# A decoder layer on eight cores: key and value products of the first and the own chunks in plain fp32

## What was changed

Keys and values of chunk 0 and of the two own chunks are plain fp32 products of the mixed tokens with the unsplit weights, which are loaded straight into buffers of their own (`w_first`) instead of through the staging buffers; chunks 1 and 2 keep the three split products, with high and low weight parts made later. For chunk 0 the statistics and the scales are taken per tile of 128 tokens, and the mixing reads the transposed tokens from PSUM, so that no scaled copy (`hT`) is made. In the cross-attention the layernorm goes tile by tile, one context product stands behind the transposes, and two pieces of work on weights stand later on VectorE.

```diff
+PLAIN = (0, PRE, PRE + 1)
+
+
+def split_before(c):
+
+    return 2 * KT * len([i for i in range(c) if i not in PLAIN])
...
+    mx_first, _ = fixed("tm_mx_first", [P, 2 * KT * CH], F32, xh0)
+    mx_last, _ = fixed("tm_mx_last", [P, 2 * KT * CH], F32, xh0)
...
-    stream = [("w", K), ("w", V), ("m", 0), ("w", KEY0)]
+    stream = [("m", 0), ("w", KEY0)]
...
+    w_first = [fixed(f"tm_w_first{i}", [P, KT, D], F32, ring0 + slot * SLOT + PANEL * 4)[0]
+               for i, slot in enumerate((R, O))]
...
-    LN_GROUPS = [(0, 3), (3, 4)]
+    LN_GROUPS = [(0, 1), (1, 2), (2, 3), (3, 4)]
...
             load_x(0)
+            for i, n in enumerate((K, V)):
+                sp.dma_start(w_first[i][:, :, :], source[n]).then_inc(first_in[i], 16)
+            load_x(1)
+            sp.dma_start(real[:, :], t["real"]).then_inc(real_in, 16)
+            load_x(2)
             load_raw(0)
             load_raw(1)
-            load_x(1)
-            sp.dma_start(real[:, :], t["real"]).then_inc(real_in, 16)
-            load_raw(2)
-            load_x(2)
-            load_raw(3)
             sp.dma_start(w_recept[:, :, :], source[R]).then_inc(recept_in, 16)
             load_x(3)
-            load_raw(4)
+            load_raw(2)
             sp.dma_start(w_out[:, :, :], source[O]).then_inc(wout_in, 16)
             load_x(4)
...
+            def tm_first_scales():
+
+                for i in range(KT):
+                    pool.wait_ge(first_var, 2 * i + 2)
+                    ins = g.tensor_tensor(sc[:, 2, i:i + 1], sc[:, 4, i:i + 1], half[:, 0:1], ALU.pow)
+                    if i % 2 == 0:
+                        link.mark(ins)
+                        link.settle()
+                        ins = g.tensor_tensor(sc[:, 3, i:i + 1], sc[:, 2, i:i + 1], sc[:, 5, i:i + 1], ALU.mult)
+                    ins.then_inc(first_scale, 1)
...
             layernorm_scales(0, LN_GROUPS, xa_stats, Chain(pool, xa_scales))
-            quantised(0)
             pool.wait_ge(bo_in, 16)
-            pool.wait_ge(xa_norm_done, TT)
+            pool.wait_ge(xa_lo_done, KT)
             for tt in range(TT):
                 g.tensor_tensor(xt[:, 1 + tt, :], xt[:, 1 + tt, :], bo[:, :], ALU.add).then_inc(bo_done, 1)
+            quantised(0)
...
+            def first_high(i):
+                act.wait_ge(first_in[i], 16)
+                s.activation(w_hi[i][:, :, :], w_first[i][:, :, :], ACT.Copy).then_inc(hi_done, 1)
...
+            def tm_first_parts():
+
+                act.wait_ge(tables_done, 5)
+                for n in range(2 * KT):
+                    if n < KT:
+                        act.wait_ge(T_done, n + 1)
+                    else:
+
+                        act.wait_ge(mx_done, n - KT + 1)
+                    tm_part(0, n)
...
             tm_normalise(0)
-            weight_high(K)
-            tm_transposed(0)
-            tm_highs(0, 0)
-            weight_high(V)
-            tm_parts(0)
-            tm_highs(0, 1)
-            tm_normalise(1)
+            tm_first_parts()
+            first_high(0)
             mags = iter(range(MAGS_TM))
             for c in range(PRE):
                 if c:
                     tm_highs(c, 1)
                 tm_exponentials(c, 0)
                 tm_exponentials(c, 1)
+                if c == 0:
+                    first_high(1)
+                    tm_normalise(1)
                 tm_transposed(c + 1)
                 tm_parts(c + 1)
-                tm_normalise(c + 2)
+                if c:
+                    tm_normalise(c + 2)
                 tm_exponentials(c, 2)
                 if c == 1:
                     weight_high(KEY0)
                 tm_exponentials(c, 3)
-                tm_highs(c + 1, 0)
+                if c + 1 < PRE:
+                    tm_highs(c + 1, 0)
+                if c == 0:
+                    tm_normalise(c + 2)
                 magnitudes(next(mags))
             c = PRE
-            tm_highs(c, 1)
             tm_exponentials(c, 0)
             tm_exponentials(c, 1)
             tm_transposed(c + 1)
@@ -839,12 +890,10 @@
             tm_receptance(c, 1)
             tm_exponentials(c, 2)
             tm_exponentials(c, 3)
-            tm_highs(c + 1, 0)
             tm_receptance(c, 2)
...
+            dve.wait_ge(tables_done, 4)
+            v.tensor_tensor(before_gain[:, :, :], rest[:, 0:2, :],
+                            vec[:, LNW:LNW + 1, :].broadcast_to([P, 2, KT]), ALU.mult).then_inc(tables_done, 1)
             stat = Chain(dve, stats)
+
+            def tm_first_statistics(i):
+                dve.wait_ge(x0_in[i], 16)
+                stat.mark(v.bn_stats(st[:, i, :], xi[:, 0, i, :]))
+                stat.settle()
+                stat.mark(v.bn_aggr(mv[:, i, :], st[:, i, :]))
+                stat.settle()
+                v.tensor_scalar(sc[:, 4, i:i + 1], mv[:, i, 1:2], 1.0 + EPS_RMS, EPS_RMS * EPS_LN, ALU.mult,
+                                ALU.add).then_inc(first_var, 1)
+                v.tensor_scalar(sc[:, 5, i:i + 1], mv[:, i, 0:1], -1.0, None, ALU.mult).then_inc(first_var, 1)
+
+            def tm_first_normalise(i):
+                dve.wait_ge(first_scale, i + 1)
+                v.tensor_scalar(xi[:, 0, i, :], xi[:, 0, i, :], mv[:, i, 0:1], sc[:, 2, i:i + 1], ALU.subtract,
+                                ALU.mult).then_inc(first_hp, 1)
...
+            def first_low(i):
+                dve.wait_ge(hi_done, i + 1)
+                v.tensor_tensor(w_lo[i][:, :, :], w_first[i][:, :, :], w_hi[i][:, :, :].bitcast(F32),
+                                ALU.subtract).then_inc(lo_done, 1)
+
+            def tm_first_mix(n):
+
+                i, k = n // KT, n % KT
+                dve.wait_ge(part_done, n + 1)
+                a = mx_part(0, n)[:, 1:CH]
+                v.scalar_tensor_tensor(out=a, in0=tm_pT(0, k)[:, 0:CH - 1], scalar=before_gain[:, i, k:k + 1], in1=a,
+                                       op0=ALU.mult, op1=ALU.add).then_inc(mx_done, 1)
+
+            def tm_first_edge():
+
+                for b, ks in ((0, slice(0, 2)), (6, slice(2, 4))):
+                    v.tensor_tensor(hT[:, ks, 0], ps[:, b:b + 2, CH - 1], vec[:, LNW, ks],
+                                    ALU.mult).then_inc(edge_done, 1)
...
-            tm_statistics(0)
+            dve.wait_ge(setup, 1)
+            tm_first_statistics(0)
+            tm_first_statistics(1)
+            tm_first_statistics(2)
+            tm_first_normalise(1)
+            tm_first_statistics(3)
+            tm_first_normalise(3)
+            dve.wait_ge(tables_done, 5)
+            for n in range(2 * KT):
+                tm_first_mix(n)
+            tm_first_edge()
+            tm_statistics(1)
+            first_low(0)
             tm_fade(0)
-            dve.wait_ge(setup, 2)
-            dve.wait_ge(tables_done, 4)
-
-            dve.wait_ge(scale_done, 1)
-            for i in range(1, KT, 2):
-                v.tensor_scalar(xi[:, 0, i, :], xi[:, 0, i, :], sc[:, 2, i:i + 1], sc[:, 3, i:i + 1], ALU.mult,
-                                ALU.add).then_inc(hp_done, 1)
-            weight_low(K)
-            tm_mix(0, range(KT))
-            tm_lows(0, 0)
-            tm_statistics(1)
-            weight_low(V)
-            tm_mix(0, range(KT, SPLITS[0]))
-            tm_lows(0, 1)
-            dve.wait_ge(real_in, 16)
             tm_fade(1)
             tm_chunk_decay(0)
-            tm_statistics(2)
+            first_low(1)
+            dve.wait_ge(real_in, 16)
             tm_recurrence(0, 0)
             tm_fade(2)
             tm_fade(3)
             tm_chunk_decay(1)
-            tm_mix(1, range(SPLITS[1]))
+            tm_mix(1, range(KT))
+            tm_statistics(2)
+            tm_mix(1, range(KT, SPLITS[1]))
             tm_lows(1, 0)
             for c in range(1, PRE):
                 tm_recurrence(c - 1, 1)
@@ -1236,17 +1320,15 @@
                 tm_recurrence(c, 0)
                 if c == 1:
                     weight_low(KEY0)
-                tm_lows(c + 1, 0)
+                if c + 1 < PRE:
+                    tm_lows(c + 1, 0)
             c = PRE
             tm_recurrence(c - 1, 1)
-            tm_lows(c, 1)
             tm_mix(c + 1, range(KT))
             tm_recurrence(c, 0)
             tm_mix(c + 1, range(KT, SPLITS[c + 1]))
-            tm_lows(c + 1, 0)
             tm_recurrence(c, 1)
-            tm_lows(c + 1, 1)
             tm_reciprocals(c, 0)
...
-            weight_low(O0)
...
-            quantise_up(0)
-            quantise_clamp(0)
+            dve.wait_ge(xa_norm_done, TT)
+            weight_low(O0)
             for k in range(KT):
                 dve.wait_ge(xa_hi_done, k + 1)
                 v.tensor_tensor(xa_lo[:, k, :], xa_pT[k], xa_hi[:, k, :].bitcast(F32),
                                 ALU.subtract).then_inc(xa_lo_done, 1)
             weight_low(O1)
+            quantise_up(0)
+            quantise_clamp(0)
...
+            def tm_first_transposes():
+
+                for i in range(KT):
```

(99 more changed lines are left out.)

## What the kernel has to compute

```python
h = rmsnorm(layernorm(x), ln1_w); sh = shift(h)          # shift: the token before
xk = h * time_mix_k + sh * (1 - time_mix_k)
xv = h * time_mix_v + sh * (1 - time_mix_v)
xr = h * time_mix_r + sh * (1 - time_mix_r)
k = xk @ W_key; v = xv @ W_value; r = sigmoid(xr @ W_recept)
# scan: out = (a + exp(u + k) v) / (b + exp(u + k)); a = ew a + exp(k) v; b = ew b + exp(k)
x = x + (r * wkv) @ W_out                                 # inside its block
# then the channel mix: x + sigmoid(xr @ W_recept2) * (square(relu(xk @ W_key2)) @ W_value2)
# then x + cross_attention(layernorm(x), context)
# then x + bitlinear ffn(layernorm(x)): weights ternary by their mean magnitude, tokens int8 by row
```

## The kernel as it stood

| | |
|---|---|
| median of 3 runs | 434.52 us (434.14 to 436.93) |
| the profiled execution's own time | 434.59 us |
| its span | 432.6 us on the slowest core (425.4 to 432.6 over the cores) |
| TensorE (PE) busy | 385.7 us, 89% of the span |
| VectorE (DVE) | 318.6 us, 74% |
| ScalarE (ACT) | 243.7 us, 56% |
| GpSimd (POOL) | 125.5 us, 29% |
| chain that ended last | PE 44%, DVE 18%, POOL 13%, ACT 10%, issue 9%, DMA 4% |

### One profiled run, no edit

How to read it: one execution, slowest core, us unless ns; L and a number is a source line. 1 busy time by engine, 2 the same in 40 slices (tenths; PEclk the granted TensorE clock), 3 DMA queues, 4 the chain that set the end, 5 groups by cost and what they waited for, 6 DMA issues and landing times.

```text
span 432.6 us, 5296 instructions; the slowest of 8 cores (425.4 to 432.6 us)
## 1 busy us (share of the span) xinstructions
PE 385.7 (89%) x1868; PEld 285.5 (66%) x1874; DVE 318.6 (74%) x553; ACT 243.7 (56%) x456; POOL 125.5 (29%) x142
## 2 busy tenths in 40 slices
PE   0389998999979999899999999978997789999995
PEld 0367886889969646678888878836784347744542
DVE  4698997986999995894939165475698882768662
ACT  1867986667733413956535075235665982536661
POOL 2153035040112225000040000056498871523110
PEclk9988998999998889998999989999998888999999
DMA  7776180603000850744560998321436562000001
GB/s 184 259 194 176 40 237 25 194 2 97 2 1 0 247 193 0 212 158 142 159 228 12 298 309 297 107 96 58 138 98 198 190 199 93 2 0 2 24 24 48
DMA packets 26728, 53.49 MB, mean 124 GB/s; under 512 B 1232, under 2 KB 1616, under 8 KB 26704
## 3 DMA queue, kind: packets, MB, share of 16 engines
q1 hardware_dynamic: 26704, 53.18, 40.2%
HBM read 52.12 MB, written 1.05 MB: 123 GB/s over the span
## 4 chain that ended last, share of the span: by engine, by line
PE 44%; DVE 18%; POOL 13%; ACT 10%; issue 9%; DMA 4%; SPq 0%; POOLq 0%; DVEq 0%; ACTq 0%
PE ps L1791 7%; PE ps L1721 5%; POOL xa_E L685 5%; PE ps L1905 4%; PE ps L1600 4%; PE ps L1595 3%; PE ps L1596 3%; DVE tm_mx L1084 3%; DMA raw<-in_w_down 3%; PE ps L1645 3%; PE ps L1849 3%; PE ps L1766 3%; PE ps L1725 2%; PE ps L1632 2%; POOL ff_wu L670 2%
## 5 line engine op out<-in xcount | busy, mean ns | idle before, releaser
L1595 PE MATMUL ps<-tm_x_hi,w_hi 128*128 128x512 f32 (+2 forms) x160 | 58.0, 375 | 6.8 <-ACT tm_x_hi L781 4.9
L1596 PE MATMUL ps<-tm_x_hi,w_lo 128*128 128x512 f32 (+2 forms) x160 | 56.7, 366 | 0.0
L1074 DVE TENSOR_TENSOR w_lo<-raw,w_hi 128x2048 fp32r<-128x2048 f32 x15 | 34.6, 2305 | 10.7 <-ACT w_hi L730 10.7
L1600 PE MATMUL ps<-tm_x_lo,w_hi 128*128 128x512 f32 (+2 forms) x160 | 39.6, 370 | 2.6 <-DVE tm_x_lo L1091 2.6
L1595 PEld LDWEIGHTS ps<-tm_x_hi,w_hi 128*128 128x128 f32 x160 | 31.9, 199 | 13.4 <-issue 5.7
L730 ACT ACTIVATE w_hi<-raw 128x2048 fp32r<-128x2048 f32 x15 | 28.6, 1916 | 14.8 <-DMA raw<-in_w_recept 5.5
L1596 PEld LDWEIGHTS ps<-tm_x_hi,w_lo 128*128 128x128 f32 x160 | 32.1, 201 | 4.4
L1600 PEld LDWEIGHTS ps<-tm_x_lo,w_hi 128*128 128x128 f32 x160 | 29.0, 203 | 8.1 <-DVE tm_x_lo L1091 3.1
L806 ACT ACTIVATE raw<-raw 128x2048 f32<-128x2048 f32 x12 | 23.0, 1915 | 15.0 <-DMA raw<-in_w_down 15.0
L1084 DVE SCALAR_TENSOR_TENSOR tm_mx<-tm_hT,rest,tm_mx 128x512 f32<-128x512 f32 (+2 forms) x47 | 27.1, 630 | 4.2 <-ACT tm_mx L766 4.2
L685 POOL TENSOR_TENSOR xa_E<-xa_E,sm 128x512 f32<-128x512 f32 x16 | 25.1, 1579 | 13.9 <-DVE sm L1407 13.9
(11 more groups left out here) (229 smaller groups left out, 989.0 us busy)
## 6 DMA issues: line engine op xcount, KB each, us to landing
raw<-in_w_gate SPq DMA_DIRECT2D x8, 1024.0 KB, 7.4
raw<-in_w_up SPq DMA_DIRECT2D x8, 1024.0 KB, 6.5
raw<-in_w_down SPq DMA_DIRECT2D x8, 1024.0 KB, 7.4
raw<-in_w_key SPq DMA_DIRECT2D x5, 1024.0 KB, 8.8
raw<-in_w_value SPq DMA_DIRECT2D x5, 1024.0 KB, 10.2
tm_xi<-in_x SPq DMA_DIRECT2D x2, 1024.0 KB, 12.0
raw<-in_w_q SPq DMA_DIRECT2D x2, 1024.0 KB, 8.2
raw<-in_w_o SPq DMA_DIRECT2D x2, 1024.0 KB, 6.9
```

The costliest lines, as they stand in the source:

```text
L1074: v.tensor_tensor(w_lo[n % RING][:, :, :], raw[home[i]][:, :, :], w_hi[n % RING][:, :, :].bitcast(F32), ALU.subtract).then_inc(lo_done, 1)
L1595: mm(out[:, 0:N[c]], w_hi[i][:, k, cols], xh[k], start=k == 0, stop=False)
L1596: mm(out[:, 0:N[c]], w_lo[i][:, k, cols], xh[k], start=False, stop=False)
L1600: ins = mm(out[:, 0:N[c]], w_hi[i][:, k, cols], xl[k], start=False, stop=k == KT - 1)
```

## Expected

TensorE was taken to pace the time mix where the change acts. Terms +7.2 +6.4 -5.7 -4.6 -3.3 summed to 0.0 us; leaning a little lower, it predicted 433 us, between 427 and 440.

## Timing with the edit

Change in run time: -1.5%.

The changed kernel takes 428.01 us (427.35 to 428.10 over four executions) against 434.33 us of the kernel before beside it: a ratio of 0.985 with an interval of 0.981 to 0.989, 6.3 us faster. The forecast was 433, between 427 and 440. Measured again later, beside other runs of the kernel before, it took 426.54 us against 433.89.

The account below looks back on a forecast made before the run.

Parts of the forecast that it names:

- a leaning: Whole kernel: vanished idle time may spare TensorE stretches of reduced granted clock, so slightly below the sum; no size given.
- Chunk 0's plain blocks cost 7.2 us: Time mix, chunk 0: eight blocks of four plain products at 3.7 us instead of 2.8 split, +7.2 us.
- The own chunks' blocks cost 6.4 us: Time mix, two own chunks: sixteen plain blocks at 1.8 us instead of 1.41 split, +6.4 us.
- Chunk 0 starts 5.7 us sooner: Kernel start: without hT copies and split, statistics per tile, the first key product comes near 15.3 us, -5.7 us.
- Stalls around the first two chunks shrink by 2 us: Time mix, first two chunks, when VectorE is full: about 2 us less TensorE stalls, part of the -4.6 us.
- The 2.6 us stall on a low part goes: Time mix: the 2.6 us TensorE waited for a low part disappear, part of the -4.6 us.
- The cross-attention's reordering brings 3.3 us: Cross-attention: weight work moves later and half the context product fills TensorE's wait for normalised tokens, -3.3 us.
- The strongest counter-case: Chunk 1: VectorE's order stalls TensorE, head start lost, plain products paid fully, about 440 us; slower by over 1%: 0.22.

Follow-up runs that it names:

- the split kernel: The changed kernel with keys and values of both own chunks split in three products again, chunk 0 still plain: 429.38 us, ratio 0.989.
- the plain one: The changed kernel with the cross-attention's start back in its old order, its own chunks plain: 427.17 us, ratio 0.984.

## Afterwards

### Why the prediction came out as it did

The range held the time, the centre did not: 433 was forecast, 428.0 measured (6.3 us faster, ratio 0.985). The terms of the forecast summed to zero, and several were mis-sized, most of them on the same side. By stretches of TensorE's path, as means of the cores in the profiled executions, the forecast's terms stand against what was measured. "Clock shortfall" is the length of a stretch times what the granted clock lacked of full speed: the most that the lower clock can have cost there (all rounded).

| stretch, us | forecast | measured | clock shortfall, before and changed |
|---|---|---|---|
| start to the first product | -5.7 | -6.8 | |
| to chunk 3 | +7.2 - 2.0 | +3.4 | 2.3, 1.1 |
| own chunks, to the first output product | +6.4 - 2.6 | -0.4 | 3.4, 1.6 |
| to the last value product of the channel mix | 0 | -2.5 | 5.8, 2.2 |
| to the first query product | -3.3 | -2.3 | 0.6, 0.9 |
| to the end | 0 | +1.3 | 3.8, 6.6 |
| sum | 0.0 | -7.3 | 15.9, 12.3 |

- **Main cause.** The time-mix part brings the gain. With the cross-attention's order put back it took 427.2 us alone, a ratio of 0.984: the whole measured gain. In it TensorE starts 6.8 us sooner, which is more than the 5.0 us that chunk 0's plain blocks cost; and in the own chunks a 3.3 us stall on a low part goes, which together with a higher granted clock outweighs 5.1 us of dearer blocks. The cross-attention's reordering alone, in the kernel before, took 429.6 us, a ratio of 0.991. The two overlap: together they end at 0.984 to 0.985. On top of the time-mix part the reordering adds 1.8 us over the mean of the cores (422.9 to 421.1, on different chips), at the slowest core 0.6.
- **The granted clock had no term in the sum, only a leaning.** On each chip the shortfall was smaller in every compared execution of every changed kernel than in any of the kernel before, so it is no chance of one profile. As a mean of the cores the shortfall was 11.5 to 14.0 us in the kernel before, against 6.7 to 8.3 with the time-mix part alone and 9.0 to 10.3 with the reordering alone, on the same chip; on another it was 12.4 to 16.3 before and 9.4 to 10.9 with the whole change. That is up to some 4 us of the changed kernel's 8.3 us in the core mean there (429.4 to 421.1). How much of it lay on the path, no run tells.
- **"Chunk 0's plain blocks cost 7.2 us" was too much.** A block of 512 tokens takes 3.43 us, not 3.7: the 5.54 us from which I took a product's 0.92 run up to the modelled end of the last of six products, and the last two records of twelve stood in a stretch with a granted clock of 0.81 (core 4, 285.47 to 286.50 us). Against 2.80 us split, eight blocks cost 5.0 us. The Trainium skill, FP8 and Floating Point Precision, TensorE Precision Notes, gives true fp32 "4 passes through PE array". The trace fits: a plain product takes 0.86 us, 0.21 us a pass if there are four, and each of the split block's twelve products 2.80 / 12 = 0.23 us, so that four passes cost less than 4/3 of three.
- **"The own chunks' blocks cost 6.4 us" was a little too much.** 1.74 us against 1.42, times 16, is 5.1. Where chunk 3 was split, chunk 4 began at 117.3 to 117.5 us; where it was plain, at 120.3 to 120.4. The 1.92 us that the forecast read for a plain block of 258 tokens came from blocks of 256 tokens, the first of which began at reduced clock (0.52 in the first 0.6 us, core 4).
- **"Chunk 0 starts 5.7 us sooner": it was 6.8** (20.8 to 14.0 us). The head start is what pays for chunk 0's plain products. Holding it back by 5.2 us, with all products as they are, cost 3.4 us in the mean of the cores (430.0 us for the slowest).
- **"Stalls around the first two chunks shrink by 2 us" failed.** From the first key product to chunk 3 TensorE waited 3.7 us before and 3.9 after (means of the cores). The waits on VectorE and on high parts shrank, but 2.6 to 2.8 us are now spent on chunk 1's normalised tokens, against 0.5. Their load behind two megabytes of weights is the smaller part of it: VectorE waited for it 0.9 to 1.2 us. Four small GpSimd steps for the scales took 6.6 us beside VectorE making the weights' low parts, where the same steps took 1.65 us for another chunk in the kernel before. No run takes the two apart.
- **The head start shrank from 6.8 to 3.4 us at chunk 3** because of the plain blocks' 5.0 us, and the stalls' 0.2; 1.1 us less clock shortfall works against them, and 0.7 us are left unexplained.
- **"The 2.6 us stall on a low part goes" was right and under-sized.** It was 3.3 us as a mean of the cores. With the own chunks split again it came back at 3.7, and beside it the granted clock fell to 0.83 in that stretch on core 1, against 1.00 with plain products. From chunk 4's first product to the first output product the split kernel took 25.4 us and the plain one 21.4 on the same chip. Of these 4.0 us the stall explains 3.7, less 8 x 0.32 = 2.6 us that the split blocks save, and 2.9 us are left. The granted clock can have cost up to 2.3 of them: that is its shortfall over 100 to 150 us in the split kernel, against 0.0 in the plain one.
- **Plain products in chunk 3 were no part of the gain.** With chunk 3 split and only chunks 0 and 4 plain, the kernel took 424.6 us, a ratio of 0.979, and the outputs began 2.7 us earlier. The gain of the own chunks comes from chunk 4, where the low parts stood behind the recurrence of chunk 3 on VectorE.
- **"The cross-attention's reordering brings 3.3 us" was right in mechanism.** The gap from the last value product to the first query went from 12.1 to 9.0 us where it was made alone, and to 9.8 to 10.2 with the rest of the change. The 1.15 and 1.39 us of two GpSimd steps became 0.19 and 0.55 with no VectorE instruction beside them. The Trainium skill, GPSIMD Engine Reference, Key points, says that GpSimd shares its SBUF interfaces with VectorE and contends with some of its instructions; these four numbers fit that, though no run shows that the two VectorE instructions beside them were of that kind.
- **The strongest counter-case, 440 us by a chunk 1 stuck behind VectorE, did not happen.** Chunk 1's transposes did wait, 2.6 to 2.8 us, but all of TensorE's stalls up to chunk 3 came to 3.9 us, against 3.7 before the change.
- **The channel mix gained without an edit of its own.** It took 103.8 us in the profiled execution of the kernel before and 101.4 to 102.4 in all others, though its instructions are the same. In the kernel before the two cores at full clock took 101.2 and 101.4 us for it, the six that were granted less (0.81 to 0.99 in slices of 10 us) 103.3 to 105.4; in the other kernels the cores at full clock took 101.2 to 103.1. So it goes with the clock for the most part, and the forecast had no term for it.
- **What stays open.** Why the kernel before is granted less clock: the time-mix part alone and the reordering alone both lowered the shortfall, so their gains overlap there too, and it is one possible reason why the parts do not add up. Nor did a run keep chunk 0 split with the rest of the early start, so what its plain products are worth by themselves is not shown.

### What to carry to other kernels

Before trading a three-product split for plain fp32, price the spacing of both blocks and ask where the split's vector work is on the path: here it was seen to pay in the chunk where a low part stood behind other VectorE work, and not in the one ahead of it. In the first chunk it came together with an early start that was worth more than its price. A head start survives only as far as the next chunk's preparation allows; look at what its transfer was put behind, and at small GpSimd steps beside large VectorE work. Take the spacing of matmuls from a long run of equal records, not from the span of a few or from the start of the next kind. An idle stretch of TensorE may cost twice, once as waiting and once as granted clock; so compare the granted clock of all executions before a gain is put down to instructions.

### What the runs showed of the hardware

- One plain fp32 product of 128x128 by 512 columns is spaced 0.86 us; three fp32r products of the same shape take 0.70 us. The plain form costs 3.43 / 2.80 = 1.23 times, at 258 columns 1.74 / 1.42 = 1.23 times.
- A single wait of 3.7 us in an otherwise filled stretch went with a granted clock of 0.83 over the 10 us around it, on core 1; without the wait it was 1.00.
- Two GpSimd steps on 128x1 numbers took 1.15 and 1.39 us beside VectorE instructions over 128x2048, and 0.19 and 0.55 us without. Four steps on 128x4 numbers took 6.6 us where VectorE made two low parts of weights beside them, and 1.65 us where it made none.
